# A two-layer graph kernel on one core: the mean negated on GpSimd, layer one's sums fed with two fp16 parts, and a new order of the calls

**Trace summary.** How to read it: one execution, slowest core, us unless ns; L and a number is a source line. 1 busy time by engine, 2 the same in 40 slices (tenths; PEclk the granted TensorE clock), 3 DMA queues, 4 the chain that set the end, 5 groups by cost and what they waited for, 6 DMA issues and landing times.

```text
span 331.9 us, 7420 instructions
## 1 busy us (share of the span) xinstructions
PE 284.4 (86%) x2234; PEld 221.4 (67%) x2234; DVE 252.2 (76%) x836; ACT 230.5 (69%) x403; POOL 234.8 (71%) x263
## 2 busy tenths in 40 slices
PE   8578979799989896997999799899889898966852
PEld 7356656777858685784787678668668676844542
DVE  3675886688989895787879798689698887785452
ACT  2655266797779785776977795888677896676640
POOL 3798439786978687796877659599969556766250
PEclk9799999799999997999999999999999999989676
DMA  7947102475737657369619283685483364264445
GB/s 225 309 138 247 32 16 51 111 177 129 159 64 165 156 138 139 74 165 281 116 32 237 54 204 93 129 219 116 80 193 63 64 113 80 67 125 91 82 96 116
DMA packets 95036, 42.71 MB, mean 129 GB/s; under 512 B 69906, under 2 KB 86804, under 8 KB 94996
## 3 DMA queue, kind: packets, MB, share of 16 engines
q1 hardware_dynamic: 93696, 41.96, 53.5%
q10 hardware_dynamic: 1300, 0.27, 0.4%
HBM read 21.24 MB, written 4.19 MB: 77 GB/s over the span
## 4 chain that ended last, share of the span: by engine, by line
PE 24%; POOL 22%; DMA 13%; issue 12%; ACT 8%; SPq 4%; DVE 3%; POOLq 0%; DVEq 0%; ACTq 0%
DMA probT<-prob_parts 12%; POOL z L305 6%; POOL z L325 6%; POOL prob_parts L336 5%; PE gnn_b L898 3%; ACT prob_parts L482 3%; POOL rstd L316 2%; PE score_ps L1002 2%; PE gnn_b L974 2%; PE gnn_b L976 2%; PE score_ps L1004 2%; PE score_ps L1008 2%; PE value_ps L1017 2%; SPq L227 2%; ACT prob L476 2%
## 5 line engine op out<-in xcount | busy, mean ns | idle before, releaser
L336 POOL TENSOR_TENSOR prob_parts<-prob,prob_parts 128x512 f16<-128x512 f32 x64 | 77.4, 1214 | 54.9 <-ACT prob_parts L482 54.0
L305 POOL TENSOR_SCALAR z<-x_in,mean_var,rstd 128x128 f32<-128x128 f32 x64 | 62.1, 983 | 1.2 <-POOL rstd L295 1.2
L325 POOL TENSOR_SCALAR z<-x_kept,mean_var,rstd 128x128 f32<-128x128 f32 x64 | 51.5, 817 | 2.8 <-POOL rstd L316 2.8
L482 ACT ACTIVATE prob_parts<-score,exp_bias 128x512 f16<-128x512 f32 x64 | 45.8, 715 | 9.0 <-DMA probT<-prob_parts 8.7
L1017 PE MATMUL value_ps<-h_hi,probT 128*128 128x130 f16 x256 | 38.0, 228 | 14.5 <-DMA probT<-prob_parts 12.5
L731 DVE CUSTOM_DVE_ANT_0 score<-score_ps,t 128x512 f32<-128x512 f32 x64 | 42.9, 681 | 8.0 <-ACT t L468 7.9
L476 ACT ACTIVATE prob<-score,exp_bias 128x512 f32<-128x512 f32 x64 | 46.0, 718 | 1.2 <-DVE exp_bias L741 0.9
L468 ACT ACTIVATE t<-score_ps 128x512 f32<-128x512 f32 x64 | 36.6, 595 | 13.7 <-PE score_ps L1008 10.4
L1002 PE MATMUL score_ps<-h3T_hi,g3T_hi 128*128 128x512 f32 x64 | 38.7, 605 | 7.2 <-DVE h3T_lo L709 7.2
L1017 PEld LDWEIGHTS value_ps<-h_hi,probT 128*128 128x128 f16 x256 | 25.0, 100 | 23.1 <-DMA probT<-prob_parts 14.3
L1019 PE MATMUL value_ps<-h_lo,probT 128*128 128x130 f16 x256 | 37.7, 226 | 0.0
(11 more groups left out here) (99 smaller groups left out, 736.0 us busy)
## 6 DMA issues: line engine op xcount, KB each, us to landing
adj_in<-in_adj SPq DMA_DIRECT2D x64, 256.0 KB, 3.6
x_in<-in_x SPq DMA_DIRECT2D x16, 256.0 KB, 3.3
out<-y_out SPq DMA_DIRECT2D x16, 256.0 KB, 3.0
probT<-prob_parts SPq DMA_TRANSPOSE x64, 3.1
w_root_sb<-in_L_gnn_w_root ACTq DMA_DIRECT2D x2, 64.0 KB, 3.6
w_rel_sb<-in_L_gnn_w_rel ACTq DMA_DIRECT2D x2, 64.0 KB, 4.1
a_cols<-in_L_gnn_a ACTq DMA_DIRECT2D x4, 0.5 KB, 5.9
b_rows<-in_L_gnn_b ACTq DMA_DIRECT2D x2, 0.5 KB
```

The source lines that it names most:

```text
L305: last = nc.gpsimd.tensor_scalar(z1[b % 2][:, t, :], x_in[b % 4][:, t, :], mean_var1[b % 2][:, t, 0:1], rstd1[b % 2][:, t:t + 1], ALU.subt ...
L325: last = nc.gpsimd.tensor_scalar(z2[:, t, :], x2_kept[:, b, t, :], mean_var2[b % 2][:, t, 0:1], rstd2[b % 2][:, t:t + 1], ALU.subtract, AL ...
L336: nc.gpsimd.tensor_tensor(prob_parts[t % 2][:, NODES:2 * NODES], prob[t % 2][:], prob_parts[t % 2][:, 0:NODES], ALU.subtract).then_inc(s_p ...
L482: nc.scalar.activation(prob_parts[t % 2][:, 0:NODES], score[n % 3][:], ACT.Exp, scale=-1.0, bias=exp_bias[b % 2][:, t:t + 1]).then_inc(s_p ...
```

**Starting point.**

| what | value |
|---|---|
| median of 3 runs | 338.54 us (337.28 to 340.24) |
| the profiled execution's own time | 334.0 us |
| its span in the trace | 331.9 us |
| mean granted TensorE clock | 0.956 of full speed |
| TensorE matmul busy | 284.4 us (86%) |
| VectorE busy | 252.2 us (76%) |
| GpSimd busy | 234.8 us (71%) |
| ScalarE busy | 230.5 us (69%) |
| chain that ended last | PE 24%, POOL 22%, DMA 13%, issue 12%, ACT 8% |

**Reference program.**

```python
def _layernorm(x, axis=-1, eps=1e-05):
    m = jnp.mean(x, axis=axis, keepdims=True)
    v = jnp.var(x, axis=axis, keepdims=True)
    return (x - m) / jnp.sqrt(v + eps)
...
    masks = jnp.stack([mask_punct, mask_aug]).astype(encoded_spans.dtype)
    deg = jnp.maximum(masks.sum(axis=2), 1.0)[..., None]
    def conv(x, w_rel, w_root, b):
        out = jnp.einsum('bnd,de->bne', x, w_root) + b
        for r in range(R):
            agg = jnp.einsum('bij,bid->bjd', masks[r], x) / deg[r]
            out = out + jnp.einsum('bjd,de->bje', agg, w_rel[r])
        return out
    h = jax.nn.elu(conv(encoded_spans, w_rel1, w_root1, b1))
    h = jax.nn.elu(conv(h, w_rel2, w_root2, b2))
...
    scores = jnp.where(adj == 1, e_0, NEG_INF)
...
    alpha = jax.nn.softmax(scores, axis=-1)
    return jnp.einsum('bij,bjd->bid', alpha, h)
...
h = jnp.maximum(_layernorm(x, axis=-1), 0.0)
x = x + _L0_gnn_ref(h, ...)
h = jnp.maximum(_layernorm(x, axis=-1), 0.0)
x = x + _L1_gnn_ref(h, adj, ...)
```

**Modification.** It has three parts. On GpSimd, each reciprocal deviation is preceded by one more small instruction that multiplies the means by -1, and z is computed as (x + negated mean) * rstd instead of (x - mean) * rstd, for both norms. The first norm now takes the 1/4096² scale into its variance as the second one did, so that z1 and h are 4096 times larger. In layer one, the two parts of h are fp16 instead of fp32r; the mask is read as the upper fp16 half of its fp32 words, where 1.0 reads as 1.875; and VectorE divides the two weights of layer one by 4096 and 1.875 * 4096 once. The order of the calls is new in the lists of all five engines, for all batches; the calls themselves are the same but for the added ones. The three tuples that would place calls on VectorE are empty, so that each `done` stands for the same wait as before.

```diff
+Z1_ON_DVE = ()
+Z2_ON_DVE = ()
+LO_ON_DVE = ()
...
+        neg_mean1 = ring("neg_mean1", 2, [TILES])
...
-        h_hi = ring("h_hi", 2, [TILES, DIM], F32R)
-        h_lo = ring("h_lo", 2, [TILES, DIM], F32R)
+        h_hi = ring("h_hi", 2, [TILES, DIM], F16)
+        h_lo = ring("h_lo", 2, [TILES, DIM], F16)
...
+        def done(i, s_pool, s_dve, on_dve):
+
+            before = sum(k <= i for k in on_dve)
+            return (s_dve, before) if i in on_dve else (s_pool, i + 1 - before)
...
             def rstd1_of(b):
                 pool.wait_ge(s_mv1, b + 1)
-                nc.gpsimd.tensor_scalar(var_eps1[b % 2][:], mean_var1[b % 2][:, :, 1], LN_EPS, None,
-                                        ALU.add).then_inc(s_vareps1, 1)
+                nc.gpsimd.tensor_scalar(neg_mean1[b % 2][:], mean_var1[b % 2][:, :, 0], -1.0, None, ALU.mult)
+                nc.gpsimd.tensor_scalar(var_eps1[b % 2][:], mean_var1[b % 2][:, :, 1], LN_EPS,
+                                        1.0 / (H_SCALE * H_SCALE), ALU.add, ALU.mult).then_inc(s_vareps1, 1)
...
                 for t in range(TILES):
                     last = nc.gpsimd.tensor_scalar(z1[b % 2][:, t, :], x_in[b % 4][:, t, :],
-                                                   mean_var1[b % 2][:, t, 0:1], rstd1[b % 2][:, t:t + 1],
-                                                   ALU.subtract, ALU.mult)
+                                                   neg_mean1[b % 2][:, t:t + 1], rstd1[b % 2][:, t:t + 1],
+                                                   ALU.add, ALU.mult)
...
             def rstd2_of(b):
 
                 pool.wait_ge(s_mv2, b + 1)
+                nc.gpsimd.tensor_scalar(neg_mean2[b % 2][:], mean_var2[b % 2][:, :, 0], -1.0, None, ALU.mult)
...
                     last = nc.gpsimd.tensor_scalar(z2[:, t, :], x2_kept[:, b, t, :],
-                                                   mean_var2[b % 2][:, t, 0:1], rstd2[b % 2][:, t:t + 1],
-                                                   ALU.subtract, ALU.mult)
+                                                   neg_mean2[b % 2][:, t:t + 1], rstd2[b % 2][:, t:t + 1],
+                                                   ALU.add, ALU.mult)
...
+            def scale_w():
+
+
+                dve.wait_ge(s_weights, WEIGHTS * 16)
+                nc.vector.tensor_scalar(w_root1_sb[:], w_root1_sb[:], 1.0 / H_SCALE, None, ALU.mult)
+                nc.vector.tensor_scalar(w_rel1_sb[:], w_rel1_sb[:], 1.0 / (1.875 * H_SCALE), None,
+                                        ALU.mult).then_inc(s_wscaled, 1)
...
-                                               in1=h_hi[b % 2][:].bitcast(F32), op0=ALU.max,
+                                               in1=h_hi[b % 2][:], op0=ALU.max,
...
-                    pe.wait_ge(s_weights, WEIGHTS * 16)
+                    pe.wait_ge(s_wscaled, 1)
...
-                aggregate(gnn_a, (h_hi[b % 2], h_lo[b % 2]), mask[b % 4], s_agg1)
+                aggregate(gnn_a, (h_hi[b % 2], h_lo[b % 2]), mask[b % 4][:].bitcast(F16)[:, :, 1:2 * NODES:2], s_agg1)
...
-            unmask_of(0, 0); h_hi_of(0); hT_of(0); unmask_of(0, 1); inv_deg_bc_of(0); unmask_of(1, 0)
...
-            stats1_of(0); mean_var1_of(0); mask_of(0); stats1_of(1); deg_of(0); mean_var1_of(1); inv_deg_of(0)
-            h_lo_of(0); stats1_of(2); mask_of(1); mean_var1_of(2); split_b2(); scale_a(); agg1T_of(0)
...
+            stats1_of(0); mean_var1_of(0); scale_w(); mask_of(0); stats1_of(1); deg_of(0); h_lo_of(0)
...
```

More of the change, by code:

```diff
@@ L186, in tile_no, with z1_done, z2_done, prob_lo_done @@
             return b * TILES + t
+        def done(i, s_pool, s_dve, on_dve):
+            before = sum(k <= i for k in on_dve)
+            return (s_dve, before) if i in on_dve else (s_pool, i + 1 - before)
+        def z1_done(b):
+            return done(b, s_z1, s_z1_dve, Z1_ON_DVE)
+        def z2_done(b):
+            return done(b, s_z2, s_z2_dve, Z2_ON_DVE)
+        def prob_lo_done(n):
+            return done(n, s_problo, s_problo_dve, LO_ON_DVE)
         def wait_alone(eng, s_held, *waits):
@@ new lines, in _ @@
+            transpose_of(1, 2); transpose_of(1, 3); transpose_of(2, 0); transpose_of(2, 1); store(0); load_x(8)
+            transpose_of(2, 2); transpose_of(2, 3); store(1); load_adj(8, 0); load_adj(8, 1); load_adj(8, 2)
+            load_adj(8, 3); transpose_of(3, 0); transpose_of(3, 1); load_x(9); transpose_of(3, 2)
+            transpose_of(3, 3); store(2); load_adj(9, 0); load_adj(9, 1); load_adj(9, 2); load_adj(9, 3)
+            transpose_of(4, 0); transpose_of(4, 1); transpose_of(4, 2); load_x(10); load_adj(10, 0)
@@ new lines, in _ @@
+            transpose_of(4, 3); load_adj(10, 1); load_adj(10, 2); load_adj(10, 3); transpose_of(5, 0); store(3)
+            transpose_of(5, 1); transpose_of(5, 2); load_adj(11, 0); load_x(11); load_adj(11, 1)
+            load_adj(11, 2); load_adj(11, 3); store(4); transpose_of(5, 3); transpose_of(6, 0)
+            transpose_of(6, 1); load_x(12); load_adj(12, 0); load_adj(12, 1); transpose_of(6, 2)
+            transpose_of(6, 3); store(5); load_adj(12, 2); load_adj(12, 3); transpose_of(7, 0)
@@ new lines, in _ @@
+            transpose_of(7, 1); load_x(13); transpose_of(7, 2); transpose_of(7, 3); load_adj(13, 0)
+            load_adj(13, 1); load_adj(13, 2); load_adj(13, 3); transpose_of(8, 0); transpose_of(8, 1)
+            load_x(14); store(6); transpose_of(8, 2); transpose_of(8, 3); transpose_of(9, 0); store(7)
+            transpose_of(9, 1); load_adj(14, 0); load_adj(14, 1); load_adj(14, 2); load_adj(14, 3); store(8)
+            load_x(15); transpose_of(9, 2); transpose_of(9, 3); load_adj(15, 0); load_adj(15, 1)
@@ new lines, in _ @@
+            transpose_of(10, 0); transpose_of(10, 1); load_adj(15, 2); load_adj(15, 3); transpose_of(10, 2)
+            transpose_of(10, 3); transpose_of(11, 0); store(9); store(10); transpose_of(11, 1)
+            transpose_of(11, 2); transpose_of(11, 3); transpose_of(12, 0); transpose_of(12, 1)
+            transpose_of(12, 2); transpose_of(12, 3); store(11); transpose_of(13, 0); transpose_of(13, 1)
+            transpose_of(13, 2); transpose_of(13, 3); store(12); transpose_of(14, 0); transpose_of(14, 1)
@@ new lines, in _ @@
+            prob_lo_of(1, 0); z2_of(2); prob_lo_of(1, 1); prob_lo_of(1, 2); rstd1_of(6); z1_of(6)
+            prob_lo_of(1, 3); rstd2_of(3); z2_of(3); prob_lo_of(2, 0); prob_lo_of(2, 1); rstd1_of(7)
+            prob_lo_of(2, 2); prob_lo_of(2, 3); z1_of(7); rstd2_of(4); z2_of(4); prob_lo_of(3, 0)
+            prob_lo_of(3, 1); rstd1_of(8); prob_lo_of(3, 2); prob_lo_of(3, 3); z1_of(8); rstd2_of(5); z2_of(5)
+            prob_lo_of(4, 0); prob_lo_of(4, 1); rstd1_of(9); prob_lo_of(4, 2); z1_of(9); prob_lo_of(4, 3)
@@ new lines, in _ @@
+            rstd2_of(10); z2_of(10); prob_lo_of(9, 0); prob_lo_of(9, 1); rstd1_of(14); prob_lo_of(9, 2)
+            prob_lo_of(9, 3); rstd2_of(11); z2_of(11); prob_lo_of(10, 0); prob_lo_of(10, 1); z1_of(14)
+            rstd1_of(15); prob_lo_of(10, 2); prob_lo_of(10, 3); rstd2_of(12); z2_of(12); prob_lo_of(11, 0)
+            z1_of(15); prob_lo_of(11, 1); prob_lo_of(11, 2); prob_lo_of(11, 3); prob_lo_of(12, 0); rstd2_of(13)
+            z2_of(13); prob_lo_of(12, 1); prob_lo_of(12, 2); prob_lo_of(12, 3); rstd2_of(14); z2_of(14)
@@ L369, in batch @@
                 for t in range(TILES):
-                    last = nc.gpsimd.tensor_scalar(z2[:, t, :], x2_again[:, t, :], mean_var2[0][:, t, 0:1],
-                                                   rstd2[0][:, t:t + 1], ALU.subtract, ALU.mult)
+                    last = nc.gpsimd.tensor_scalar(z2[:, t, :], x2_again[:, t, :], neg_mean2[0][:, t:t + 1],
+                                                   rstd2[0][:, t:t + 1], ALU.add, ALU.mult)
                 last.then_inc(r_z, 1)
@@ new lines, in _ @@
+            h3T_hi_of(1); g3T_hi_of(1); unmask_of(4, 1); e2_of(2); exp_of(0, 3); inv_deg_bc_of(4); t4_of(1, 0)
+            t4_of(1, 1); t4_of(1, 2); hT_of(4); exp_of(1, 0); t4_of(1, 3); y1_hi_of(3); unmask_of(5, 0)
+            h_hi_of(5); h3_hi_of(2); exp_of(1, 1); exp_of(1, 2); h3T_hi_of(2); g3T_hi_of(2); unmask_of(5, 1)
+            e1T_of(4); e2_of(3); exp_of(1, 3); t4_of(2, 0); t4_of(2, 1); inv_deg_bc_of(5); y1_hi_of(4)
+            t4_of(2, 2); unmask_of(6, 0); exp_of(2, 0); hT_of(5); h3_hi_of(3); exp_of(2, 1); h_hi_of(6)
@@ new lines, in _ @@
+            t4_of(2, 3); h3T_hi_of(3); g3T_hi_of(3); e1T_of(5); exp_of(2, 2); e2_of(4); exp_of(2, 3)
+            t4_of(3, 0); unmask_of(6, 1); hT_of(6); t4_of(3, 1); t4_of(3, 2); inv_deg_bc_of(6); y1_hi_of(5)
+            h_hi_of(7); exp_of(3, 0); exp_of(3, 1); h3_hi_of(4); e1T_of(6); t4_of(3, 3); unmask_of(7, 0)
+            h3T_hi_of(4); g3T_hi_of(4); exp_of(3, 2); e2_of(5); exp_of(3, 3); t4_of(4, 0); unmask_of(7, 1)
+            t4_of(4, 1); t4_of(4, 2); inv_deg_bc_of(7); h_hi_of(8); exp_of(4, 0); hT_of(7); t4_of(4, 3)
@@ new lines, in _ @@
```

(119 more changed lines are left out.)

344 lines of the change are left out of this document (112 added, 232 removed).

**After the run.** New time over old: 0.939, so faster.

The changed kernel took 317.74 us, the median of 4 runs (315.05 to 318.19), against 337.91 us (336.01 to 340.24) for the kernel before in the same comparison. The ratio is 0.939 with a 95% interval of 0.932 to 0.946, so it is faster by about 6%. The profiled execution took 315.05 us, with a span of 312.9 us and a mean granted clock of 0.974.

A forecast was written before the change was run, and what follows sets the result against it. TensorE, close to full mid-span, and waits through GpSimd were taken to bound the kernel together. z's 40 us on the chain would lose 18 and gain 2; two thirds counted: 338.5 - 10.5 = 328 us, between 318 and 340.

The forecast's parts named there:

- the cost of the new z: GpSimd's norms: a 128x128 tile falls to about 0.5 us, a norm of four from 3.6 to 2.0 us.
- the pace of the low part of prob: GpSimd's subtraction of two tensors, 1214 ns or 2.4 ns an element, borrowed as the speed of add then multiply.
- The way to the other side: GpSimd: add-then-multiply no faster, 6 to 7 us of negated means before z, ill-timed lists; about 342 us; slower by over 1%: 0.18.
- that z lies on the chain: GpSimd's z holds about 40 us of the chain that ended last; it would lose 18 and gain 2.
- the discount for TensorE: TensorE, 47 us idle, much in first and last batches, caps the gain: two thirds counted, 10.5 us.
- the fp16 parts save little: Layer one's sums on TensorE: a 191 ns weight load already lies beneath a 418 ns matmul; columns stay 512.
- the scaled weights as two small instructions: Scaling of layer one's weights: two small instructions, run once; no time was put on them.
- the order as neither gain nor loss: New call order: counted as neither gain nor loss beyond letting TensorE use the earlier z.

**Why the direction and the mechanism held, and the size did not.**

**The main cause.** The gain comes from z on GpSimd, computed as (x + negated mean) * rstd instead of (x - mean) * rstd. With that one part added to the kernel before, in the old order of calls and with the old fp32r parts, the time was 315.60 us against 334.53 us, a ratio of 0.943, beside 0.939 (0.932 to 0.946) for the whole change (317.74 against 337.91 us). With it alone taken out of the changed kernel, the time went back to 330.67 us against the same 334.53 us. What makes z shorter is the new pair of operations, with the negated mean as its scalar: in the stretches shown here, four tiles of 128x128 took 3.14 us as subtract then multiply and 1.74 us as add then multiply. One such stretch of GpSimd's timeline from the kernel before:

```profile
145.35 3.14 POOL L325 TENSOR_SCALAR z<-x_kept,mean_var,rstd 128x128 f32<-128x128 f32 x4 [0.20 <-POOL rstd L316]
```

and one from the changed kernel:

```profile
134.66 1.74 POOL L350 TENSOR_SCALAR z<-x_kept,neg_mean,rstd 128x128 f32<-128x128 f32 x4 [0.21 <-POOL rstd L341]
```

**Right: the cost of the new z, in part by luck.** The forecast put a tile at 0.5 us, from the pace of the low part of prob, a subtraction of two tensors; it took 518 and 464 ns on average. That the borrowed pace fitted is luck, as no row of the kernel before had add then multiply on a wide tile. GpSimd was to shed 52 us (the forecast's own figures make it 51) and take 6 us back for the negated means. z shed 52.4 us and the negated means cost 9.0 us. The first norm's variance instruction fell by 3.8 us, and its mean from 440 to 199 ns; as it fell to 225 ns in the kernel with z alone, where it kept its one operation, its new second operation is not the main reason. With 3.0 us more for the reciprocal deviations, GpSimd's busy time fell by 45.0 us. The way to the other side, that add then multiply runs no faster and the time rises to about 342 us, did not come (435 against 785 ns a tile); its 342 us had not been added up from any row.

**Right: that z lies on the chain; its size fitted by luck.** Taking 18 of z's 40 us off the chain of work that ended last, and adding 2 us for the negated means, gave a gain of 16 us. The kernel with z alone gained 18.9 us. But the chain did not shorten in that way: of the 42 us that z held on it, 11 us were left with z alone and nothing in the changed kernel, while TensorE's share of it grew from 24% to 42% and 46%. Links that leave the chain are replaced by others, so a sum over its links does not give the gain.

**Wrong: the discount for TensorE.** The forecast kept only two thirds of those 16 us, 10.5 us, because TensorE was at 94% in the middle of the span and much of its 47 us of idle time was thought to lie in the first and last batches. That gave 328 us with a range of 318 to 340 us; measured were 317.74 us, just below it, a gain of 20.2 us. So the term that failed is the 10.5 us. The idle time did lie there for the larger part, 27.4 us of it, and little of that went away. But the 20.2 us in between were more than the 16 us to be gained, so they gave no reason for a cut:

| TensorE's idle time | before | z alone | the whole change |
|---|---|---|---|
| first 40 us of the span | 9.6 us | 8.0 us | 8.5 us |
| in between | 20.2 us | 7.9 us | 9.0 us |
| last 51.9 us of the span | 17.7 us | 16.5 us | 16.5 us |
| span | 331.9 us | 314.5 us | 312.9 us |
| mean granted clock | 0.956 | 0.958 | 0.974 |

At nearly the same granted clock, z alone took 15.2 us off the idle time, 12.3 us of them in between, where the forecast allowed 10.5 us in all. Without the discount the forecast would have been 322.5 us, so the discount is 5.5 us of a miss of 10 us. For the rest, the 16 us were themselves too small beside 18.9 us with z alone and 20.2 us with the whole change; how much of this is z's and how much the granted clock's stays open.

A limit does show, but further down. Stepwise, from GpSimd's busy time and the time of the run:

| kernel | GpSimd busy | time | gained per us that GpSimd shed in this step |
|---|---|---|---|
| before | 234.8 us | 334.5 us | |
| two of four tiles add then multiply | 217.4 us | 325.0 us | 9.5 / 17.4 = 0.55 |
| all four tiles | 193.2 us | 315.6 us | 9.4 / 24.2 = 0.39 |
| z for only two tiles, the others left out | 159.6 us | 314.5 us | 1.1 / 33.6 = 0.03 |

The executions of one such kernel differ by up to 5 us, so the first two steps are not told apart; the third is clearly worth less. The discount belongs to that step, where TensorE is busy for 282.5 of 313.1 us; it was applied to the first two, before which GpSimd still was 22% and 16% of the chain. The better way would have been to ask how much of TensorE's idle time lay in the middle, and what stood waiting for z: the 33.0 us for which ScalarE did, and the 10.6 us ahead of TensorE's transposes of h3, of which 2.2 us were left with z alone, pointed to it.

**Right: the fp16 parts save little.** With fp32r parts put back in the changed kernel the time was 317.31 us. The weight loads did fall from 191 to 97 ns, but beneath matmuls of 387 to 418 ns.

**Too low: the scaled weights as two small instructions.** The two scalings take 0.45 us, but VectorE stands idle for 6.2 us before them until the parameters have landed, with the first mask behind them: it is begun at 12.05 us instead of 8.49 us. Whether this delay reaches the end no run shows, as every kernel with the scaling has it in this place.

**Close to right: the order as neither gain nor loss.** With the old lists in the changed kernel the time was 318.57 us. While z is slow, the new order and the fp16 parts together bring 1.2% (0.983 to 0.993), and this does not show beside the gain of z. ScalarE waited 33.0 us for z before, 20.6 us with the new order and the old z, 8.4 us with the new z alone and 4.1 us with both, so it is likely that both shorten the same waits; that is argued and not tested.

**What stays open.** TensorE's busy time fell by 5.5 us in the changed kernel although its work is the same. It was 280.0 us with the fp32r parts put back, so their weight loads are not the main reason. It goes with the mean granted clock of the profiled executions: busy time times clock, an estimate of the work, is 271.9 us before (0.956), 271.6 us after (0.974) and 272.7 us with the fp32r parts (0.974). Why these executions were granted more stays open; the changed kernel's own executions ranged from 0.954 to 0.974.

**What to carry to other kernels.**

On GpSimd, look at the nanoseconds per element of each form and compare them with other forms of the same engine: 6.1 ns for subtract then multiply beside 2.3 ns for a subtraction of two tensors was the sign that a rewriting of the same arithmetic could pay, and one small added instruction for each norm bought it. Before a gain is cut down for a nearly full engine, see where that engine's idle time lies and what stands waiting for the work that gets shorter; idle time at both ends is no cap as long as that in between, here 20.2 us, is more than the gain. Expect the gain to end: here a microsecond off GpSimd was worth about half of one at first and next to nothing at the end. And price an added instruction by what it waits for: two scalings of 0.45 us put a wait of 6.2 us ahead of the first mask.

**What the runs showed of the hardware that was not expected.**

GpSimd's tensor_scalar took 0.785 us for a 128x128 fp32 tile as subtract then multiply (3.14 us for four) and 0.435 us as add then multiply (1.74 us for four). The first scalar also came from another tensor, the negated means, and no run takes that apart from the pair of operations. A one-operation form was not faster than a two-operation one: multiplying 128x4 means by -1 took 0.23 us in the stretches of GpSimd's timeline after the change, and add then multiply on the same shape 0.20 us.

GpSimd's subtraction of two 128x512 tensors took 1.16 us in its shortest stretches, 2.3 ns an element. The Trainium skill's page "GPSIMD Engine Reference", section 3.1, puts a two-input operation at about 2.6 cycles an element at 1.2 GHz, which makes 1.11 us, an estimate; the trace agrees.

TensorE took the mask as every second fp16 value of the fp32 words without a loss: 387 ns on average for 512 columns with either part of h, against 418 and 392 ns for the fp32r mask in the changed kernel with the fp32r parts put back.
